# Attention score products on half the rows of the array, two heads at a time, with a second small product

## The edit

The stacks of product rows no longer hold one head in 128 rows but two heads, in two strips of 64 partitions; head `pair` of each strip lies at the same column. Of the nine products of parts, eight (64 rows) are in `q_stack` and `k_stack`; the ninth, of the two smallest parts, is in `q_small` and `k_small` with the three rows of the negated maximum. A score is now two accumulating matmuls, each on 64 rows: the first with the eight products, the second with the small rows. `score_pair` issues them in the order first of strip 0, first of strip 1, second of strip 0, second of strip 1. A maximum unit covers one half of the keys for two heads, one matmul of 64 rows for each strip, into two banks, and no longer holds the ninth product; VectorE reduces each bank to a column and joins the two halves of the keys once per half group with an elementwise minimum. The stacks of a group are loaded with 24 DMAs in place of 9, the first ones by ScalarE's queue too, and the rows of the maximum are stored with two DMAs in place of one.

```diff
-    MAX_ROW = P - PARTS
+    ROWS = P // 2
+    STRIPS = 2
+    PAIRS = GH // STRIPS
...
-    SLOADS = 3 * PARTS
+    SLOADS = 24
+    FIRST_LOADS = 12
...
-        q_stack = sb("q_stack", [P, BUF, 2, GH, HALF], BF16)
-        k_stack = sb("k_stack", [P, BUF, GH, T], BF16)
+
+
+
+        q_stack = sb("q_stack", [P, BUF, 2, PAIRS, HALF], BF16)
+        k_stack = sb("k_stack", [P, BUF, PAIRS, T], BF16)
+        q_small = sb("q_small", [P, BUF, 2, PAIRS, HALF], BF16)
+        k_small = sb("k_small", [P, BUF, PAIRS, T], BF16)
         v_aug = sb("v_aug", [P, BUF, NT, GH, VW], F32)
-        neg_max = sb("neg_max", [P, 2, 16], F32)
-        max_rest = sb("max_rest", [P, 2, 2, 16], F32)
-        max_parts = sb("max_parts", [P, 2, P // 16, 16], BF16)
+        neg_max = sb("neg_max", [P, 2, 2, 16], F32)
+        neg_best = sb("neg_best", [P, 2, 16], F32)
+        max_rest = sb("max_rest", [P, 2, 16], F32)
+        max_parts = sb("max_parts", [P, 2, P], BF16)
...
+        def head_of(turn):
+
+            return turn % STRIPS * PAIRS + turn // STRIPS
...
+        k_of_pair = k_parts_dram.rearrange("b a d (g s h) t -> b g s a d (h t)", s=STRIPS, h=PAIRS)
+        q_of_pair = q_parts_dram.rearrange("b part d half (g s h) t -> b g s half d part (h t)", s=STRIPS, h=PAIRS)
+        def stack_rows(strip, a):
+            first = ROWS * strip + a * PARTS * D
+            return slice(first, first + partners(a) * D)
+        def partners(a):
+            return PARTS if a < PARTS - 1 else PARTS - 1
+        def load_k_rows(queue, n, buf, strip, a, landed):
+            source = k_of_pair[n // GPB, n % GPB, strip, a]
+            queue.dma_start(k_stack[stack_rows(strip, a), buf].rearrange("r h t -> r (h t)"),
+                            source.unsqueeze(1).to_broadcast([D, partners(a), PAIRS * T])).then_inc(landed, 16)
+        def load_q_rows(queue, n, buf, strip, a, half, landed):
+            queue.dma_start(q_stack[stack_rows(strip, a), buf, half].rearrange("r h t -> r (h t)"),
+                            q_of_pair[n // GPB, n % GPB, strip, half, :, 0:partners(a)]).then_inc(landed, 16)
+        def first_loads(queue, strip):
+            for a in range(PARTS):
+                if a == PARTS - 1:
+                    queue.wait_ge(half_stored[0], PARTS * 16)
+                    for part in range(PARTS):
+                        load_q_rows(queue, 0, 0, strip, part, 0, first_half_landed)
+                queue.wait_ge(k_stored[a], 16)
+                load_k_rows(queue, 0, 0, strip, a, first_half_landed)
...
             def load_stack(n, buf):
-                for a in range(PARTS):
-                    load_k_rows(n, buf, a, stack_landed[buf])
+                for strip in range(STRIPS):
+                    for a in range(PARTS):
+                        load_k_rows(sp, n, buf, strip, a, stack_landed[buf])
+                        for half in range(2):
+                            load_q_rows(sp, n, buf, strip, a, half, stack_landed[buf])
+                load_small(n, buf)
+
+            def load_small(n, buf):
+                b, g, last = n // GPB, n % GPB, PARTS - 1
+                for strip in range(STRIPS):
+                    rows = slice(ROWS * strip, ROWS * strip + D)
+                    sp.dma_start(k_small[rows, buf].rearrange("r h t -> r (h t)"),
+                                 k_of_pair[b, g, strip, last]).then_inc(stack_landed[buf], 16)
                     for half in range(2):
-                        load_q_rows(n, buf, a, half, stack_landed[buf])
+                        sp.dma_start(q_small[rows, buf, half].rearrange("r h t -> r (h t)"),
+                                     q_of_pair[b, g, strip, half, :, last]).then_inc(stack_landed[buf], 16)
             def store_max_rows(half, buf):
-                sp.dma_start(q_stack[MAX_ROW:P, buf, half].rearrange("p h t -> p (h t)"),
-                             max_turned[:, half, :]).then_inc(max_row_landed[half], 16)
+                for strip in range(STRIPS):
+                    first = ROWS * strip + D
+                    sp.dma_start(q_small[first:first + PARTS, buf, half].rearrange("p h t -> p (h t)"),
+                                 max_turned[MAXROWS // STRIPS * strip:MAXROWS // STRIPS * (strip + 1), half, :])\
+                        .then_inc(max_row_landed[half], 16)
...
-            for a in range(PARTS):
-                sp.wait_ge(k_stored[a], 16)
-                load_k_rows(0, 0, a, first_half_landed)
-                if a == 1:
-
-                    sp.wait_ge(half_stored[0], PARTS * 16)
-                    load_q_rows(0, 0, 0, 0, first_half_landed)
-            for a in range(1, PARTS):
-                load_q_rows(0, 0, a, 0, first_half_landed)
+            first_loads(sp, 0)
...
             def max_unit(e, buf):
-                tile, h = e // GH, e % GH
-                for half in range(2):
-                    mm = nc.tensor.matmul(max_ps[:, e % 2, half, :],
-                                          q_stack[0:MAX_ROW, buf, tile // HS2, h, tile % HS2 * P:(tile % HS2 + 1) * P],
-                                          k_stack[0:MAX_ROW, buf, h, half * HALF:(half + 1) * HALF],
+                tile, pair, keys = e // GH, e // 2 % PAIRS, e % 2
+                for strip in range(STRIPS):
+                    rows = slice(ROWS * strip, ROWS * (strip + 1))
+                    mm = nc.tensor.matmul(max_ps[:, e % 2, strip, :],
+                                          q_stack[rows, buf, tile // HS2, pair, tile % HS2 * P:(tile % HS2 + 1) * P],
+                                          k_stack[rows, buf, pair, keys * HALF:(keys + 1) * HALF],
                                           start=True, stop=True)
                 mm.then_inc(rows_ready, 1)
...
-            def score_tile(n, u, j, first, last):
-
-                half, tile, h = u // (GH * HS), (u // GH) % NT, u % GH
-                if not (first and u < RING - 1):
-
-                    pe.wait_ge(ring_drained, fill_rank(n, u, last) - (RING - 1))
-                nc.tensor.matmul(ring_ps[:, slot(fill_rank(0, u, last)), :],
-                                 k_stack[:, j % BUF, h, tile * P:(tile + 1) * P],
-                                 q_stack[:, j % BUF, half, h, :],
-                                 start=True, stop=True).then_inc(ring_filled, 1)
+            def score_pair(n, s, pair, j, first, last):
+
+                half, tile, buf = s // HS, s % NT, j % BUF
+                for strip in range(STRIPS):
+                    rows, u = slice(ROWS * strip, ROWS * (strip + 1)), GH * s + STRIPS * pair + strip
+                    if not (first and u < RING - 1):
+
+                        pe.wait_ge(ring_drained, fill_rank(n, u, last) - (RING - 1))
+                    nc.tensor.matmul(ring_ps[:, slot(fill_rank(0, u, last)), :], k_stack[rows, buf, pair, tile * P:(tile + 1) * P],
+                                     q_stack[rows, buf, half, pair, :], start=True, stop=False)
+                for strip in range(STRIPS):
+                    rows, u = slice(ROWS * strip, ROWS * (strip + 1)), GH * s + STRIPS * pair + strip
+                    nc.tensor.matmul(ring_ps[:, slot(fill_rank(0, u, last)), :], k_small[rows, buf, pair, tile * P:(tile + 1) * P],
+                                     q_small[rows, buf, half, pair, :], start=False, stop=True).then_inc(ring_filled, 1)
...
-                        for u in range(GH * s + 2 * part, GH * s + 2 * (part + 1)):
-                            score_tile(n, u, j, first, last)
-                            if last and s >= FREE:
-                                beside_last_group((s - FREE) * (GH + 1) + u % GH)
+                        score_pair(n, s, part, j, first, last)
+                        if last and s >= FREE:
+                            beside_last_group((s - FREE) * (GH + 1) + 2 * part)
+                            beside_last_group((s - FREE) * (GH + 1) + 2 * part + 1)
...
+            first_loads(act, 1)
...
-                        nc.scalar.activation(probs[:, s % 2, h, :], ring_ps[:, slot(fill_rank(0, u, last)), :], ACT.Exp,
+                        nc.scalar.activation(probs[:, s % 2, head_of(h), :], ring_ps[:, slot(fill_rank(0, u, last)), :], ACT.Exp,
                                              scale=SCALE).then_inc(ring_drained, 1)
...
-            nc.vector.memset(k_stack[P // 2:P, 0, :, :], 1.0).then_inc(ones_set, 1)
+            nc.vector.memset(k_small[:, :, :, :], 1.0).then_inc(small_set, 1)
...
             def take_max(n, e):
-                tile, h = e // GH, e % GH
-                column = h * (NT // 2) + tile % (NT // 2)
+                tile, pair, keys = e // GH, e // 2 % PAIRS, e % 2
+                column = pair * HS2 + tile % HS2
                 dve.wait_ge(rows_ready, GUNITS * n + e + 1)
-                nc.vector.tensor_reduce(neg_max[:, tile // (NT // 2), column:column + 1],
-                                        max_ps[:, e % 2, :, :].rearrange("p k t -> p (k t)"), AX.X, ALU.max,
```

(84 more changed lines are left out.)

## The computation

```python
x = inputs.reshape(B, T, 16, 8).transpose(0, 2, 1, 3)
q = x * rotation_params[None, :, None, :]
k = x * entangle_params[None, :, None, :]
v = x
attn_scores = jnp.einsum('bhid,bhjd->bhij', q, k) / np.sqrt(8)
attn_weights = jax.nn.softmax(attn_scores, axis=-1)
out = jnp.einsum('bhij,bhjd->bhid', attn_weights, v)
...
x = _layernorm(x + attention(x))
x = _layernorm(x + ffn(x))   # sigmoid gate, squared relu
```

## Where the time went without the edit

| | |
|---|---|
| median time of three runs | 449.22 us |
| span of the profiled execution | 447.4 us |
| TensorE matmul busy | 406.0 us (91%) |
| VectorE busy | 356.7 us (80%) |
| ScalarE busy | 298.5 us (67%) |
| GpSimd busy | 50.6 us (11%) |
| chain that ended last, TensorE's share | 83% |
| of it: L432 (weigh), L421 (scores), L403 (maximum) | 27%, 25%, 25% |
| DMA over the span | 15.57 MB, mean 35 GB/s |

### Profiler output for the unedited kernel

How to read it: one execution, slowest core, us unless ns; L and a number is a source line. 1 busy time by engine, 2 the same in 40 slices (tenths; PEclk the granted TensorE clock), 3 DMA queues, 4 the chain that set the end, 5 groups by cost and what they waited for, 6 DMA issues and landing times.

```text
span 447.4 us, 7379 instructions
## 1 busy us (share of the span) xinstructions
PE 406.0 (91%) x2197; PEld 130.3 (29%) x2237; DVE 356.7 (80%) x420; ACT 298.5 (67%) x584; POOL 50.6 (11%) x106
## 2 busy tenths in 40 slices
PE   4088999999999999999969999999999999999854
PEld 3011222222222232322212222222222232445423
DVE  5399888888888888888856888888888888797766
ACT  5400577777777777777747777777777777666671
POOL 9900010001000100000000100010001000012321
PEclk9999999999999999999998999999999999999986
DMA  5536300021002100110012000300000000000020
GB/s 147 149 91 216 98 11 3 0 72 37 3 0 67 42 2 1 54 55 1 1 48 66 1 2 3 105 3 0 3 0 3 1 1 2 0 3 1 1 70 25
DMA packets 10997, 15.57 MB, mean 35 GB/s; under 512 B 2448, under 2 KB 8464, under 8 KB 10384
## 3 DMA queue, kind: packets, MB, share of 16 engines
q1 hardware_dynamic: 10960, 15.08, 11.4%
HBM read 10.68 MB, written 4.19 MB: 33 GB/s over the span
## 4 chain that ended last, share of the span: by engine, by line
PE 83%; DVE 7%; issue 3%; DMA 2%; ACT 2%; SPq 2%; POOL 0%; POOLq 0%; ACTq 0%; DVEq 0%
PE ring_ps L432 27%; PE ring_ps L421 25%; PE max_ps L403 25%; DVE neg_max L789 2%; PE max_ps L451 1%; ACT probs L718 1%; DMA q_stack<-q_parts 1%; DMA columns<-in_L_ffn_mu_k_dram 1%; PE max_ps L475 1%; PE max_ps L483 1%; PE ring_ps L411 1%; DMA q_stack<-max_turned 1%; SPq L281 0%; PE ring_ps L475 0%; DVE qk_parts L876 0%
## 5 line engine op out<-in xcount | busy, mean ns | idle before, releaser
L789 DVE TENSOR_REDUCE neg_max<-max_ps 128x1 f32<-128x1024 f32 x256 | 301.6, 1219 | 69.2 <-PE max_ps L403 69.2
L718 ACT ACTIVATE probs<-ring_ps 128x512 f32<-128x512 f32 x512 | 267.9, 604 | 89.1 <-PE ring_ps L421 79.7
L403 PE MATMUL max_ps<-k_stack,q_stack 125*128 125x512 bf16 x512 | 163.6, 403 | 15.5 <-DMA q_stack<-q_parts 11.9
L421 PE MATMUL ring_ps<-q_stack,k_stack 128*128 128x512 bf16 x472 | 148.1, 384 | 6.9 <-issue 4.8
L432 PE MATMUL ring_ps<-probs,v_aug 128*32 128x512 f32 x1024 | 137.0, 607 | 0.1
L421 PEld LDWEIGHTS ring_ps<-q_stack,k_stack 128*128 128x128 bf16 x512 | 40.3, 97 | 149.9 <-ACT probs L718 124.9
L403 PEld LDWEIGHTS max_ps<-k_stack,q_stack 125*128 125x128 bf16 x512 | 49.1, 100 | 71.4 <-DVE neg_max L789 21.1
L1013 POOL TENSOR_TENSOR max_parts<-neg_max,no_max 128x16 bf16<-128x16 f32 x16 | 3.5, 220 | 345.1 <-DVE neg_max L789 345.1
L432 PEld LDWEIGHTS ring_ps<-probs,v_aug 128*32 128x32 f32 x1024 | 20.2, 108 | 52.5 <-ACT probs L718 45.2
L664 ACT ACTIVATE max_turned<-ring_ps 48x128 bf16<-48x128 bf16 x16 | 4.3, 270 | 37.2 <-PE ring_ps L411 37.2
L1055 POOL TENSOR_TENSOR rstd<-var_eps,minus_half 128x4 f32<-128x4 f32 (+1 forms) x10 | 9.0, 899 | 37.3 <-DVE var_eps L846 37.3
(11 more groups left out here) (72 smaller groups left out, 123.5 us busy)
## 6 DMA issues: line engine op xcount, KB each, us to landing
k_stack<-k_parts SPq DMA_DIRECT2D x24, 192.0 KB
q_stack<-q_parts SPq DMA_DIRECT2D x48, 96.0 KB
q_parts<-qk_parts SPq DMA_DIRECT2D x10, 128.0 KB, 3.4
k_parts<-qk_parts SPq DMA_DIRECT2D x5, 256.0 KB, 3.2
x_sb<-in_L_attn_inputs_dram SPq DMA_DIRECT2D x4, 256.0 KB, 3.6
out_dram<-o_sb SPq DMA_DIRECT2D x3, 256.0 KB, 2.2
q_stack<-max_turned SPq DMA_DIRECT2D x16, 12.0 KB
out_dram<-o_sb SPq DMA_DIRECT2D x2, 128.0 KB, 1.8
```

The lines of the kernel that those rows point to most:

```text
L403: mm = nc.tensor.matmul(max_ps[:, e % 2, half, :], q_stack[0:MAX_ROW, buf, tile // HS2, h, tile % HS2 * P:(tile % HS2 + 1) * P], k_stack[0 ...
L421: nc.tensor.matmul(ring_ps[:, slot(fill_rank(0, u, last)), :], k_stack[:, j % BUF, h, tile * P:(tile + 1) * P], q_stack[:, j % BUF, half, ...
L718: nc.scalar.activation(probs[:, s % 2, h, :], ring_ps[:, slot(fill_rank(0, u, last)), :], ACT.Exp, scale=SCALE).then_inc(ring_drained, 1)
L789: nc.vector.tensor_reduce(neg_max[:, tile // (NT // 2), column:column + 1], max_ps[:, e % 2, :, :].rearrange("p k t -> p (k t)"), AX.X, AL ...
```

## On the chip

The kernel now needs 8.9% more time.

The changed kernel takes 488.46 us (median of 4 runs, 487.97 to 489.47) against 449.34 us before (4 runs, 448.12 to 449.87): ratio 1.0889, 95% interval 1.0849 to 1.0929. It is 39.1 us slower. The profiled execution's span is 486.4 us, against 447.4 before.

The account below looks back on a forecast made before the run. The prediction took a loop through ScalarE (score, exponential, bank release, fourth score, maximum unit, weighing) to bound the step at 3.04 us: 449 + 27 for 128 steps + 4 for strip changes = 480 us, range 464 to 515.

Parts of the forecast that it names:

- 27 us for the steps: Steady steps: the loop through ScalarE grows by 0.21 us per step, over 128 steps +27 us.
- TensorE's throughput doesn't matter after the change: Steady step: side-by-side strips cut TensorE's own work by 0.43 us to 2.40, while the loop through ScalarE takes 3.04.
- before the change two limits coincided at 2.83 us: Steady step before: TensorE nearly full at 2.83 us, and the same 2.83 us also a loop through ScalarE.
- the loop gains nothing: Loop of score, exponential, bank release, fourth score, maximum unit, weighing: no gain from the change, 0.21 us more per step.
- The step, forecast as 3.04 us: Steady step after the change: release 1.29, fourth score 0.44, maximum unit 0.32, weighing 0.99; sum 3.04 us.
- The allowance of 3 to 6 us for changes between row strips and column strips: TensorE switching strip modes twice a step, priced by no row: 0.02 to 0.05 us per step.
- The start I put at zero: Kernel start: more, smaller loads and fewer memsets, taken to cost 0 us.
- The last stage: End of the kernel: no term of its own; all 128 steps were priced alike at 0.21 us more.
- The chance of a faster kernel: Unseen slack in the loop lets VectorE's 2.36 and TensorE's 2.40 us set a 2.45 us step: 400 us; faster 0.08.
- Strips that don't overlap: Score and maximum pairs on TensorE take 0.85 us each, step 3.6 us, kernel near 545 us; chance 12%.

## Looking back

### Why the prediction was right, and which terms were off

The main cause of the 39.1 us is the second score matmul on a loop through ScalarE: with three score banks, the fourth score of a step waits for the first one's exponential. A step grew from 2.83 to 3.04 us by it, which is 24.0 us in the 117 steps that also hold maximum units. With the second matmuls taken out, and everything else of the change kept (the scores then lack the ninth product and the maximum), the kernel took 433.7 us instead of 488.5, and a step 2.60 us. The other cause is the queue of SyncE, which brought the first score 8.7 us later.

The forecast of 480 us was near by its mechanism, and in part by luck: it had 27 us for the steps and 4 for changes between strips, 31 in all, where 39.1 were measured. It had 3 us too much for the steps of the loop and 4 for changes that cost nothing more, and it left out a start 8.7 us later and a longer last stage; the errors partly cancelled.

- **That TensorE's throughput doesn't matter after the change** was right. Two strips of 64 rows run side by side (a pair of matmuls every 0.21 to 0.23 us, the time of one before), TensorE's busy share fell from 91% to 82%, and the kernel still got slower. With the same work reordered, both maximum units in the gap in which TensorE waits for ScalarE, it took 463.8 us: 24.6 us less. The Trainium skill warns in TensorEngine Tiling (Array Packing), section Performance Considerations, that tiling speeds up TensorE and not the evacuation of PSUM; the trace agrees, with the addition that here it is the evacuation's latency: ScalarE is busy 64% of the time.
- **That before the change two limits coincided at 2.83 us** (the release, and TensorE's own three scores and one maximum unit, both about 1.07 us) was implied by the rows. With exponentials on half the columns the kernel before stayed as it was (ratio 0.9996), and the changed one took 27.2 us less. So ScalarE's release sets the step only after the change.
- **That the loop gains nothing** was said too broadly; the sum behind it was right. Of the 0.43 us that a step's two maximum units lost, one half stood ahead of the release, where TensorE waits for ScalarE anyway. The other half stood behind it and was a gain of 0.21 us: without the second matmuls the step is 2.60 us and not 2.83. The second matmul costs 0.43 us, once 0.21 ahead of the exponential and once behind the release, and 0.21 more than before is left.
- **The step, forecast as 3.04 us from 1.08 + 0.21 (one matmul more ahead of the exponential), 0.44 (fourth score), 0.32 (one overlapped maximum unit) and 0.99 (weighing)**, measured 3.03 to 3.04 us. In the trace: 1.29 us to the release, 0.75 to the weighing, 0.99 to the next step.
- **The allowance of 3 to 6 us for changes between row strips and column strips** was not needed in a steady step, since the sum without it gives 3.04. The weighing starts 0.10 us later than the last 0.21 us slot ends, both before (152.40 + 0.43 + 0.10 = 152.93) and after (154.45 + 0.42 + 0.10 = 154.97), and from it to the next step are 0.99 us in both: going from row strips to column strips and back was not dearer than going from the full array. The Trainium skill, in TensorEngine Tiling (Array Packing), section Tiling Modes, has a change of tiling mode drain TensorE; the 0.10 us is where such a drain could sit, which no run here shows by itself.
- **"The start I put at zero" was the mis-sized term**: the first score came 8.7 us later. The first rows of the maximum were ready at 42.9 us, 2.1 us earlier than before. But SyncE's queue issues 24 loads for a group where it issued 9, each of the large ones at some 0.7 us, and these rows stood behind them and the second batch's stores until 53.17. With only those rows sent by ScalarE's queue the gain was 1.9 us, because the next rows stood behind the next 24 loads; with half of group 1's loads moved too it was 9.2 us. The Trainium skill says in DMA: Bandwidth & Descriptors, section Rules for kernel authors, that spreading DMAs over issuing engines gives no bandwidth and only saves the sequencer's issue time; the runs agree that a shorter queue was worth 9 us here, and none of them tests the bandwidth.
- **The last stage was left out**: the last eleven steps have parts of the feed-forward network in place of maximum units, and the forecast gave them 0.21 us each as well. With the last weighing they took 42.1 us before (385.65 to 427.76, start to start of a weighing) and 46.9 after (419.76 to 466.63), 4.8 more, some 2.4 beyond that price.
- **The rest**: of 39.0 us of span, 8.7 are the start, 24.0 the 117 steps, 4.8 the last stage and 1.4 the 14 steps before it that turn maxima, which grew by 0.1 us more than the others (3.26 against 3.10 us in the first group, before 2.95 against 2.89). The first two steps took 0.5 us more than the loop says (56.49 to 63.34, before 47.80 to 53.74), and about the same was won at a pause in the middle of both kernels (10.7 us for two weighings, before 10.9, where the loop says 0.4 more).
- **The chance of a faster kernel**, by slack in the loop, found no support: the step was release-bound from the third one on. **Strips that don't overlap** (near 545 us) are ruled out by the pairs in the timeline.

What stays open: a fourth score bank was not tried (the ring's three banks, the accumulator and the maximum units' four are eight, and the kernel uses no others), and why the last stage's steps and the first two grew by more than 0.2 us was not isolated.

### What to carry to other kernels

Before cutting an engine's work, find the loop that runs through its consumer (fill, drain, release of the bank, what the engine has queued behind the release) and price it beside the engine's own work. When both are equal, less work ahead of the release gains nothing, less work behind it does, and a longer way to the first result counts twice, once ahead of the drain and once behind the release. In an engine with a fixed order, put work that waits for nobody into the gap ahead of the release, not behind it. When one DMA is split into several small ones, count issue time on the queue and look which short, urgent transfer stands behind them.

### What the runs showed of the hardware

The cost of issuing a DMA did not follow its size: `k_stack` loads took 0.70 us to issue at 192 KB (before, at 28.93) and 0.70 us at 96 KB (after, at 32.43). The `q_small` loads of 16 KB took 0.31 us each (two in 0.62 at 25.99), but the stores of the maximum's rows, of only 6 KB, 0.73 us each at 150.29 (two in 1.46). An exponential of 256 columns took 0.38 us where one of 512 took 0.60: halving it saved 37%. With the first rows of the maximum sent by ScalarE's queue, TensorE's granted clock behind the wait of 6.7 us was 0.50 from 78.1 to 83.2 us, and eight matmuls of a weighing took 1.93 us where they take 1.06 at 1.00. Behind the wait of 11.8 us in the changed kernel the granted clock reads 1.00, and pairs of matmuls still followed each other at 0.39 to 0.47 us, about twice the steady time, until the first weighing.
